# A gated delta-rule layer on eight cores: the gate projection moved into the recurrence, state rows by parity, the coupling product by columns

## Chip, cores, metric

One Trainium2 chip, eight NeuronCores, each with one batch element of 2048 tokens by 1024 channels. The cores exchange nothing. The metric is the device time of the slowest core, in microseconds.

## The reference, cut to what matters

```
x   = layernorm(x)                                  # 2048 x 1024 per core, 16 heads of 64
q,k,v,gate = x Wq', x Wk', x Wv', x Wg'             # beta = sigmoid(x Wb')
alpha = exp(-exp(A_log) * softplus(x Wa' + dt))     # one decay per head and token
q,k normalized per head
per token:  S = alpha S;  delta = (v - k'S) * beta;  S = S + k delta';  y = q'S
ctx = rmsnorm(y, norm_w) * silu(gate)
x   = x + layernorm(ctx Wo' + bo)
x   = x + layernorm(mxfp6(layernorm(x)) mxfp6(Wf)' + bf)
```

Everything is computed in both kernels.

## The kernel before, in words

**First stage.** The tokens are taken in 16 pairs of 64-token windows (128 tokens, loop over `i`). For each pair TensorE turns x (`turn8(s_xn, ...)`), ScalarE copies it out (`spread_x`, line 1108), and then TensorE projects: decay (line 800), k, q, v, beta, gate (`project`, line 743, sixteen 128x512 bf16 matmuls for each weight), through three PSUM banks that rotate over the list `PPK`. Between these it works on the pair before, `j = i - 1`: turns k, q, beta and the scaled copies (lines 733, 769), and multiplies k and q with k (`scores`). Results are written to DRAM by SP: `st_v`, `st_g` (the gate), `st_k2`, `st_kt`, `st_qt`, `st_be`, `st_qk`, `st_a`, and the diagonal blocks `dc`. GpSimd multiplies kd, k2, qd (lines 575 to 583), rounds the FFN weight in `round_w` (lines 566, 568) for i = 3 to 10, then multiplies the gate with norm_w (line 588) and scales the next block of weight (line 595). VectorE evicts and masks; `weight_out` waits for `round_w`, `weight_max` (lines 1414 to 1422) follows, and then the decay chain of the next pair (lines 1468 to 1474). ScalarE loads its function table three times a pair: Ln/Exp, Sigmoid, Silu. The weights themselves are loaded first, by GpSimd's queue, in the order a, k, q, v, b, g, o.

**Recurrence.** 32 windows `w` of eight chunks `c` of eight tokens. A pair `q` of windows has 16 slots (`slot = (w % 2) * 8 + c`). A chunk is a round over three engines: VectorE's `solve` (lines 1574 to 1587), TensorE's `turn_u` (line 915), ScalarE's eviction (line 1220), TensorE's `take_off` for the next chunk (line 925), and after odd chunks a second `take_off` for the rest of the window, which waits for VectorE (`rd`). In that round TensorE's idle time is filled by hand: `post(q, slot, part)` issues the query products, the output projection of the pair before and the FFN of the one before that; and where a slot is not 4 or 11, one or two products whose result nobody reads (line 948, 19 of 128x512 a pair). `close(w)` ends a window: eight transposes (line 966), two copies of 64x512 (`utk`, lines 1356 and 1690), the state products (line 978) by halves of heads, `snew` (line 1696), `remembered(w + 1)` (line 888) and the Y products (line 988). GpSimd computes the 8x8 inverses of window w two windows ahead (`inverses`, lines 642 to 677); its last part is the 4x4 coupling product, row by row: four products and six sums, one of them in place for each column (lines 662, 671, 674, 677). SP loads each window's operands two windows ahead (`load_wide`, `load_kt`, `load_ad`, `load_qt`) and each pair's (`load_v`, `load_state`, `load_g`, `load_x`), in the order of one list, each behind the semaphore that frees its buffer.

After the last window a tail of three pairs' post work remains.

Of the kernel before, what the change touches and what calls it, by code (L numbers as in the profile page):

```python
# [64 lines left out]
class Dry:  # L65
# [15 lines left out]
    "st_v", "st_g", "st_k2", "st_kt", "st_qt", "st_be", "st_qk", "st_a", "dc",  # L81
# [11 lines left out]

# [6 lines left out]

    "ute", "ua", "uh", "xb0", "xb1", "utk0", "ysq", "yrs", "cte", "wor", "ors", "ao", "frs", "xnf", "xde", "ffr", "grs", "bo2",
# [6 lines left out]
def build_program():  # L108
    nc = bass.Bass("TRN2", target_bir_lowering=False)
# [28 lines left out]
    d_g = scratch("sg", (NPAIR, 128, D), BF16)  # L138
# [29 lines left out]
    s_wf = sbuf("wf_", (128, NP * D), BF16)  # L168
    s_b3 = sbuf("b3_", (35, D), BF16)
# [4 lines left out]
    s_w = {m: sbuf("w_" + m, (128, NP * D), BF16, ph0) for m in "kqvbg"}  # L174
# [15 lines left out]
    s_nw = sbuf("nw", (128, DH), F32, ph0)  # L190
# [9 lines left out]
    s_g = sbuf("g_", (128, D), BF16, ph0)  # L200
# [23 lines left out]
    s_are = sbuf("are", (128, 2 * 4096), F32, ph1)  # L224
    s_tx = sbuf("tx_", (128, 2 * 3072), F32, ph1)
    s_bd = sbuf("bd", (128, 4 * 2 * NP * 56), F32, ph1)
    s_s = sbuf("s_", (128, 2 * 512), F32, ph1)
    s_ad = sbuf("ad", (128, 2 * 512), F32, ph1)
# [3 lines left out]
    s_lv = sbuf("lv", (128, 2 * D), BF16, ph1)  # L232
    s_lkt = sbuf("lkt", (128, 2 * 512), F32, ph1)
    s_lqt = sbuf("lqt", (128, 2 * 512), F32, ph1)
    s_lb = sbuf("lb", (128, 2 * 512), BF16, ph1)
    s_bb = sbuf("bb", (128, 256), F32, ph1)
    s_z = sbuf("z_", (128, 512), F32, ph1)
    s_zt = sbuf("zt", (128, 256), F32, ph1)
    s_pd3 = sbuf("pd3", (128, 1792), F32, ph1)
    s_lk2 = sbuf("lk2", (128, 2 * D), F32, ph1)  # L240
    s_lqk = sbuf("lqk", (128, 2 * D), F32, ph1)
    s_lg = sbuf("lg", (128, 2 * D), BF16, ph1)
    s_xr = sbuf("xr", (128, 2 * D), F32, ph1)
    s_uh = sbuf("uh", (128, 2 * 512), F32, ph1)
    s_utk = sbuf("utk", (128, D), F32, ph1)
# [40 lines left out]
    PPK = ["al", "k0", "k1", "q0", "q1", "v0", "v1", "pt", "b0", "b1", "g0", "g1"]  # L286
# [45 lines left out]
    def sync(e):  # L332
        for out, in_ in ((s_idf[:], d_idf), (s_idb[:], d_idb), (s_mask[:], d_mask),
                         (s_mrow[:], d_mrow), (s_lrow[:], d_lrow), (s_reset[:], d_reset),
                         (s_esel[:], d_esel), (s_d8[:], d_d8), (s_hm[:], d_hm), (s_dt[:], d_dt), (s_neal[:], d_alog),
                         (s_nw[:], d_nw.unsqueeze(0).broadcast_to((128, DH)))):
# [42 lines left out]
        def load_state(p):  # L379
            b = p % 2  # L380
            e.dma_start(out=s_lk2[:, b * D:(b + 1) * D], in_=d_k2[p]
                        ).then_inc(*tick("lk2%d" % b, p, 16))
            e.dma_start(out=s_lqk[:, b * D:(b + 1) * D], in_=d_qk[p]
                        ).then_inc(*tick("lqk%d" % b, p, 16))

        def load_g(p):
            b = p % 2
            for w2 in range(2):
                for h2 in range(2):
                    dst = s_lg[h2 * 64:(h2 + 1) * 64, b * D + w2 * 512:b * D + (w2 + 1) * 512]  # L390
                    src = d_g[p, w2 * 64:(w2 + 1) * 64, :].rearrange("t (h g e) -> t g h e", g=2, e=DH)
                    e.dma_start(out=dst.rearrange("p (h e) -> p h e", e=DH), in_=src[:, h2]
                                ).then_inc(*tick("lg%d" % b, p, 16))
# [22 lines left out]
        for i in range(NPAIR + 1):  # L416
            if i == NPAIR:
# [4 lines left out]
                e.wait_ge(*at("ppf", (NPAIR - 1, "g1")))  # L422
# [28 lines left out]
            if i < NPAIR:  # L451
                e.wait_ge(*pp_at(i, "v0"))
# [32 lines left out]
            if i < NPAIR:  # L485
                e.wait_ge(*at("k2", i))
                e.dma_start(out=d_k2[i], in_=s_k2[:]).then_inc(*tick("st_k2", i, 16))
                e.wait_ge(*at("gn", i))
# [20 lines left out]
        for w in range(NW):  # L509
# [16 lines left out]
            if w % 2 == 0:  # L526
                if w + 2 < NW:
                    e.wait_ge(*at("qs", w))
                    load_qt(w + 2)
# [1229 lines left out]
```

## Time and profile before

| | us |
|---|---|
| runs shown | 1565.07, 1577.49, 1602.99; median 1577.49 |
| span of the profiled execution (slowest core) | 1564.8 |
| spans of the eight cores | 1544.8 to 1564.8 |
| PE busy | 1169.5 (75%) |
| DVE busy | 933.1 (60%) |
| ACT busy | 838.4 (54%) |
| POOL busy | 988.8 (63%) |
| DMA | mean 142 GB/s; HBM read 168.49 MB, written 63.96 MB |

Shares over the whole span mix three stages. The chain that ended last goes 45% over PE, 21% over DVE, 10% issue, 7% ACT, 5% POOL. The first stage ends near 543 us, the recurrence starts near 578 and its last window closes near 1496.

### The profile page before, as it was taken

To read this page: it belongs to the slowest core of one execution; us is meant where nothing else is said; L and a number is where in the kernel's file an instruction comes from. 1 tells how busy PE (TensorE), PEld (TensorE's weight loads), DVE (VectorE), ACT (ScalarE), POOL (GpSimd) and SP (SyncE) were. 2 spreads that over 40 slices of the span, in tenths; PEclk is the share of its full clock that TensorE was granted. 3 is DMA by queue.
4 is the path that set the end of the run, shared out by engine and by line. 5 is a ranking of instruction groups with operands and counts; after the bars stand their busy time and mean duration, and the time that the engine had idled before them with its cause. 6 is when DMAs were issued, how large, how long until landed. Compare 5 with 4: busy or idle time off the path is not lost.

```text
span 1564.8 us, 33078 instructions; the slowest of 8 cores (1544.8 to 1564.8 us)
## 1 busy us (share of the span) xinstructions
PE 1169.5 (75%) x10096; PEld 618.4 (40%) x10096; DVE 933.1 (60%) x2404; ACT 838.4 (54%) x2307; POOL 988.8 (63%) x881
## 2 busy tenths in 40 slices
PE   0569888888898627578788787878878878888862
PEld 0234444444444314335344444444434434444420
DVE  1335776776554314446767767767776776776752
ACT  0146556656656413345666665665655666566532
POOL 6103446546232344857888888898898798888522
PEclk9789999999999855575987897797887788789776
DMA  9945445444435497956566856766676576575000
GB/s 154 176 92 183 144 141 177 146 145 159 138 118 178 111 201 158 186 123 144 124 148 141 187 125 160 173 150 152 146 170 140 137 183 152 145 178 118 28 27 27
DMA packets 184692, 222.34 MB, mean 142 GB/s; under 512 B 86819, under 2 KB 107587, under 8 KB 184522
## 3 DMA queue, kind: packets, MB, share of 16 engines
q1 hardware_dynamic: 176570, 207.61, 53.7%
q0 software_dynamic: 7952, 12.62, 5.3%
q8 instruction: 87, 1.43, 0.4%
q14 instruction: 83, 0.68, 0.2%
HBM read 168.49 MB, written 63.96 MB: 149 GB/s over the span
## 4 chain that ended last, share of the span: by engine, by line
PE 45%; DVE 21%; issue 10%; ACT 7%; SPq 6%; POOL 5%; DMA 4%; another core or an unknown queue 1%; DVEq 0%; POOLq 0%; ACTq 0%
PE bank L743 11%; PE bank L1006 7%; PE bank L925 6%; PE bank L948 3%; DMA w_v<-Wv 3%; DVE p_ L1584 3%; DVE p_ L1574 3%; PE bank L978 2%; PE bank L888 2%; PE bank L915 2%; DVE bank L1580 2%; DVE p_ L1578 2%; PE bank L904 2%; DVE cx L1630 2%; SPq L362 2%
## 5 line engine op out<-in xcount | busy, mean ns | idle before, releaser
L925 PE MATMUL bank<-bd,utc 64*64 64x64 f32 (+3 forms) x1280 | 155.6, 324 | 83.7 <-ACT utc L1220 54.6
L1574 DVE TENSOR_TENSOR p_<-tx_,bank 128x128 f32<-128x128 f32 x256 | 72.0, 281 | 237.9 <-PE bank L925 171.8
L1244 ACT ACTIVATE bd<-ad,hm 128x96 f32<-128x96 f32 (+1 forms) x512 | 184.1, 419 | 43.3 <-DMA sqk<-qm_ 31.2
L575 POOL TENSOR_TENSOR kd_<-kh_,gneg_ 128x1024 f32<-128x1024 bf16 x16 | 30.4, 1902 | 245.8 <-PE bank L769 192.3
L925 PEld LDWEIGHTS bank<-bd,utc 128*64 128x64 f32 (+1 forms) x1280 | 85.2, 165 | 188.5 <-issue 186.8
L1220 ACT COPY utc<-bank 64x128 f32<-64x128 f32 x224 | 58.0, 259 | 188.7 <-PE bank L915 188.4
L671 POOL TENSOR_TENSOR pd<-are,tx_ 128x512 f32<-128x512 f32 (+2 forms) x96 | 156.4, 1629 | 0.0
L915 PE MATMUL bank<-idf,u_ 128*64 128x128 f32 x224 | 75.0, 335 | 102.9 <-DVE u_ L1587 91.0
L948 PE MATMUL bank<-wo_,idb 128*128 128x512 bf16 x304 | 124.7, 476 | 0.0
L1230 ACT COPY u_<-bank 128x32 f32<-128x32 f32 x224 | 41.8, 187 | 151.4 <-DVE p_ L1584 146.0
L677 POOL TENSOR_TENSOR tx_<-tx_,pd 128x256 f32<-128x256 f32 x96 | 102.1, 1064 | 13.8
L1006 PE MATMUL bank<-wo_,ct 128*128 128x512 bf16 x256 | 103.5, 472 | 1.4 <-ACT ct L1274 1.4
L1587 DVE TENSOR_REDUCE u_<-p_ 128x32 f32<-128x256 f32 x224 | 94.1, 420 | 7.7
L915 PEld LDWEIGHTS bank<-idf,u_ 128*64 128x64 f32 x224 | 27.7, 124 | 167.0 <-issue 164.9
L1006 PE MATMUL bank<-wf_,ct 128*128 128x512 bf16 x256 | 91.2, 454 | 2.6 <-ACT ct L1280 2.6
L1584 DVE TENSOR_TENSOR p_<-tx_,bank 128x128 f32<-128x128 f32 x256 | 73.5, 287 | 8.8
L588 POOL TENSOR_TENSOR g_<-g_,nw 128x1024 bf16<-128x1024 bf16 x16 | 41.8, 2612 | 57.7 <-ACT g_ L1208 57.7
L687 POOL TENSOR_TENSOR ya<-xq,sm 128x1024 f32<-128x1024 f32 x16 | 30.6, 1912 | 71.6 <-DVE sm L1626 71.6
L904 PE MATMUL bank<-s_,lqt 64*64 64x64 f32 x1024 | 70.7, 278 | 3.4 <-issue 3.4
L1580 DVE TENSOR_REDUCE bank<-p_ 128x32 f32<-128x128 f32 x256 | 73.2, 286 | 0.0
L674 POOL TENSOR_TENSOR tx_<-pd 128x256 f32<-128x256 f32 x96 | 64.5, 672 | 13.8
L1578 DVE TENSOR_TENSOR p_<-tx_,bank 128x128 f32<-128x128 f32 x256 | 71.6, 280 | 0.1
(195 smaller groups left out, 3081.1 us busy)
## 6 DMA issues: line engine op xcount, KB each, us to landing
are<-sdc SPq DMA_DIRECT2D x64, 1024.0 KB, 14.3
x_<-x SPq DMA_DIRECT2D x16, 512.0 KB, 7.2
sk<-k_ SPq DMA_DIRECT2D x16, 512.0 KB, 7.0
skt<-kt_ SPq DMA_DIRECT2D x16, 512.0 KB, 2.8
sqt<-qt_ SPq DMA_DIRECT2D x16, 512.0 KB, 3.6
sa<-am_ SPq DMA_DIRECT2D x16, 512.0 KB, 4.0
sqk<-qm_ SPq DMA_DIRECT2D x16, 512.0 KB, 5.8
lkt<-skt SPq DMA_DIRECT2D x32, 256.0 KB, 15.1
```

The source lines that it names most:

```text
L671: dp = own(e.tensor_tensor(pd, xk[:, :, :, 0:i + 1], row, ALU.mult))
L677: last = e.tensor_tensor(xi, xi, pd[:, :, :, j], ALU.add)
L743: mm = e.matmul(bank[:], s_xt[:, (i % 2) * D + fb * 128:(i % 2) * D + (fb + 1) * 128], w_tile(m, fb, oh), start=(fb == 0), stop=(fb == 7))
L915: e.transpose(P_UT[0:64, 0:128], s_u[:, (c % 2) * 64:(c % 2 + 1) * 64], s_idf[:]).then_inc(*tick("utf", (w, c)))
L925: mm = e.matmul(r[h2 * 64:(h2 + 1) * 64, :, lo * 8:hi * 8], s_utc[0:k1, u0 + h2 * 64:u0 + (h2 + 1) * 64], bd[:, h2, :, (lo - 1) * 8:(hi - ...
L948: e.matmul(P_SU[:], s_idb[:], s_wo[:, n * 512:(n + 1) * 512], start=True, stop=True, skip_group_check=True)
L1006: e.matmul(P_PO[oh][:], s_ct[:, n * 128:(n + 1) * 128], wt[:, n * D + oh * 512:n * D + (oh + 1) * 512], start=(n == 0), stop=False)
L1244: block = e.activation(out=bd[:, :, hp], in_=ad, func=AF.Copy, scale=s_hm[:, hp:hp + 1])
L1574: first = e.tensor_tensor(p1, sq4(t3, 0), row4(r3[:, :, 0:4]), ALU.mult)
L1578: e.tensor_tensor(p2[:, :, :, 0:4], sq4(t3, 16), row4(r3[:, :, 4:8]), ALU.mult).then_inc(*tick("rd", (w, c)))
L1580: first = e.tensor_reduce(out=ua, in_=p1, axis=AX.X, op=ALU.add)
L1584: joined = e.tensor_tensor(p2[:, :, :, 4:8], sq4(t3, 32), row4(ua), ALU.mult)
```

## The change

**Gate.** Its projection leaves the first stage. SP stores the transposed x of each pair instead (`d_xt`, `st_x`), in place of the gate. In the recurrence `load_turned` brings it back, and `gate(p, n0, n1)` issues its sixteen matmuls in slots 0 to 3 of pair p itself, in the banks `P_PO`; the useless products of slots 0 to 3 (2, 1, 2, 1) go. ScalarE loads the Silu table in slot 3 (with a dummy activation), applies Silu to both halves in slot 4, and loads Ln in slot 5. `place_gate` moves the result within SBUF into the layout of the context, four DMAs, for slot 3 of the next pair. norm_w is now the scale of the copy of the transposed context (`cte`). In the first stage x of the next pair is turned between the two halves of beta. Two table loads a pair instead of three there.

**Parity rows.** k2 and qk are loaded by window, even heads in partitions 0 to 63, odd pairs in 64 to 127. `close` has four 128x128 transposes, two copies of 128x256, state products in another order with one bank per parity; `snew`, `fade` and `remembered` go by parity. Within the Y products TensorE waits once for itself (`yh`).

**Coupling by columns.** Four products and three sums, with the same number of elements.

The descriptor scratch is halved (8192 bytes), and SBUF is laid out anew.

```diff
-    nc = bass.Bass("TRN2", target_bir_lowering=False)
+    nc = bass.Bass("TRN2", target_bir_lowering=False, dynamic_dma_scratch_size=8192)
...
+        def load_state(w):
+            b = w % 2
+            for dst, scr, name in ((s_lk2, d_k2, "lk2"), (s_lqk, d_qk, "lqk")):
+                src = bass.AP(scr.tensor, w * 64 * D, [[128, 2], [D, 64], [256, 4], [1, 128]])
+                e.dma_start(out=dst[:, b * 512:(b + 1) * 512], in_=src).then_inc(...)
+        def place_gate(p):
+            e.wait_ge(*at("gs", (p, 1)))
+            if p >= 1:
+                e.wait_ge(*at("ctx", p - 1))
...
         for w in range(NW):
             q = w // 2
+            if w >= 1 and w + 1 < NW:
+                e.wait_ge(*at("yq", w - 1))
+                load_state(w + 1)
...
-            e.wait_ge(*pp_at(i, "g1"))
-            e.tensor_tensor(hd(s_g[:]), hd(s_g[:]), s_nw[:].unsqueeze(1).broadcast_to((128, H, DH)),
-                            ALU.mult).then_inc(*tick("gn", i))
...
+            x0 = own(e.tensor_tensor(onto(0), column(0), coupling(0), ALU.mult))
+            q1 = own(e.tensor_tensor(parts(s_z[:], 1), column(1), coupling(1), ALU.mult))
+            own(e.tensor_tensor(parts(s_px[:, 0:512], 2), column(2), coupling(2), ALU.mult))
+            q3 = own(e.tensor_tensor(parts(s_px[:, 512:768], 3), column(3), coupling(3), ALU.mult))
+            (then three sums: onto(1), onto(2), onto(3))
...
-                for oh in range(2):
-                    project(i, "b", oh)
-                project(i, "g", 0)
+                project(i, "b", 0)
                 if i + 1 < NPAIR:
                     turn8(s_xn, (i + 1, "x"))
-                project(i, "g", 1)
+                project(i, "b", 1)
...
-            if slot not in (4, 11):
+            if slot > 4 and slot != 11:
...
+        def gate(p, n0, n1):
+            for n in range(n0, n1):
+                oh, fb = n // NP, n % NP
+                mm = e.matmul(P_PO[oh][:], s_lt[:, b * D + fb * 128:b * D + (fb + 1) * 128],
+                              s_wg[:, fb * D + oh * 512:fb * D + (oh + 1) * 512], start=(fb == 0), stop=(fb == 7))
+        GATE = (((0, 0), (0, 0), (0, 2)), ((2, 3), (3, 6), (6, 8)), ((8, 9), (9, 11), (11, 12)),
+                ((12, 13), (13, 15), (15, 16)))
...
+                if slot == 3:
+                    e.activation(out=s_sm[:, 216:217], in_=s_eps[:, 0:1], func=AF.Silu)
+                if slot == 4:
+                    for oh in range(2):
+                        e.wait_ge(*at("gf", (q, oh)))
+                        e.activation(out=s_gs[:, oh * 512:(oh + 1) * 512], in_=P_PO[oh][:], func=AF.Silu)
+                if slot == 5:
+                    e.activation(out=s_sm[:, 216:217], in_=s_eps[:, 0:1], func=AF.Ln)
```

## Rows read from the trace of the kernel before

**Rows 1.** Spans of the cores: span, mean granted TensorE clock.

```profile
core 5: 1564.8 us, clock 0.838
```

**Rows 2.** Groups by line, whole span: busy, mean ns, idle before, releasers.

```profile
L677 POOL TENSOR_TENSOR tx_<-tx_,pd 128x256 f32<-128x256 f32 x96 | 102.1, 1064 | 13.8
...
L1574 DVE TENSOR_TENSOR p_<-tx_,bank 128x128 f32<-128x128 f32 x256 | 72.0, 281 | 237.9 <-PE bank L925 171.8 <-POOL tx_ L677 36.0 <-PE bank L888 28.9
```

**Rows 3.** Timeline of PE, first pair: start, duration, idle before and its releaser.

```profile
74.65 5.84 PE L743 MATMUL bank<-w_b,xt_ 128*128 128x512 bf16 x16 [7.57 <-DMA w_b<-Wb]
91.34 3.57 PE L743 MATMUL bank<-w_g,xt_ 128*128 128x512 bf16 x8 [10.84 <-DMA w_g<-Wg]
...
98.03 0.61 PE L800 MATMUL bank<-xt_,wa_ 128*16 128x128 bf16 x8 [0.23 <-ACT xt_ L1108]
```

**Rows 4.** Timelines of PE and of ACT, a plain pair of the first stage.

```profile
446.81 0.61 PE L800 MATMUL bank<-xt_,wa_ 128*16 128x128 bf16 x8 [1.16 <-ACT xt_ L1108]
...
474.73 0.61 PE L800 MATMUL bank<-xt_,wa_ 128*16 128x128 bf16 x8 [1.01 <-ACT xt_ L1108]
...
440.16 1.28 ACT L1202 ACT_TABLE_LOAD   x1 [1.14 <-PE bank L743]
441.45 1.09 ACT L1202 ACTIVATE be_<-bank 128x512 bf16<-128x512 f32 x2
```

**Rows 5.** Timelines of PE, DVE and POOL, pairs that quantize the weight.

```profile
242.59 0.61 PE L800 MATMUL bank<-xt_,wa_ 128*16 128x128 bf16 x8 [1.01 <-ACT xt_ L1108]
271.98 0.61 PE L800 MATMUL bank<-xt_,wa_ 128*16 128x128 bf16 x8 [1.01 <-ACT xt_ L1108]
...
272.37 1.23 DVE L1443 TENSOR_TENSOR fx_<-fv_,fq_ 128x1024 bf16<-128x1024 f32 x1 [5.40 <-POOL fv_ L568]
...
272.37 3.23 POOL L588 TENSOR_TENSOR g_<-g_,nw 128x1024 bf16<-128x1024 bf16 x1 [0.17 <-ACT g_ L1208]
...
150.59 0.18 DVE L1417 TENSOR_SCALAR fq_<-fq_ 128x32 f32<-128x32 f32 x1
...
274.84 0.80 DVE L1417 TENSOR_SCALAR fq_<-fq_ 128x32 f32<-128x32 f32 x1
```

**Rows 6.** Timelines of SP's queue, POOL and ACT at the recurrence's start.

```profile
604.71 3.98 SPq L392 DMA_DIRECT2D lg<-sg  x4
...
630.64 0.72 POOL L645 TENSOR_TENSOR z_<-are,lb 128x256 f32<-128x256 f32 x1 [12.70 <-DMA are<-sdc]
...
635.67 0.86 ACT L1244 ACTIVATE bd<-ad,hm 128x224 f32<-128x224 f32 x2 [12.11 <-DMA ad<-sa]
```

**Rows 7.** Timelines of PE and of ACT, slots 1 to 6 of pair 10.

```profile
1169.21 0.76 PE L925 MATMUL bank<-bd,utc 128*64 128x320 f32 x4 [1.47 <-DVE p_ L1578]
...
1172.97 0.39 PE L915 MATMUL bank<-idf,u_ 128*64 128x128 f32 x1 [1.02 <-DVE u_ L1587]
...
1177.76 0.42 PE L915 MATMUL bank<-idf,u_ 128*64 128x128 f32 x1
...
1173.84 1.44 ACT L1244 ACTIVATE bd<-ad,hm 128x96 f32<-128x96 f32 x5
1176.71 0.19 ACT L1230 COPY u_<-bank 128x32 f32<-128x32 f32 x1 [1.44 <-DVE p_ L1584]
...
1181.74 0.86 ACT L1244 ACTIVATE bd<-ad,hm 128x224 f32<-128x224 f32 x2
1183.53 0.19 ACT L1230 COPY u_<-bank 128x32 f32<-128x32 f32 x1 [0.94 <-DVE p_ L1584]
```

**Rows 8.** Stretches of 4 us, pair 10: busy by engine, PEclk, DMA share, GB/s.

```profile
1166.00:1170.00 4.00, 1.77 (x11) 0.66 (x10) 3.83 (x9) 2.01 (x8) 3.86 (x5) 1.00 1.05 300
...
1174.00:1178.00 4.00, 3.15 (x27) 1.72 (x26) 3.93 (x7) 1.46 (x6) 3.57 (x4) 0.50 1.05 204
...
1194.00:1198.00 4.00, 2.79 (x25) 1.31 (x24) 2.70 (x7) 2.57 (x11) 3.91 (x5) 1.00 0.35 135
```

**Rows 9.** Timeline of ACT, close of a window.

```profile
1188.47 0.58 ACT L1356 COPY utk<-bank 64x512 f32<-64x512 f32 x1 [0.25 <-PE bank L966]
```

More of the change, by code:

```diff
@@ L451, in sync @@
             if i < NPAIR:
+                e.wait_ge(*at("tb", (i, "x")))
+                e.dma_start(out=d_xt[i], in_=s_xt[:, (i % 2) * D:(i % 2 + 1) * D]
+                            ).then_inc(*tick("st_x", i, 16))
                 e.wait_ge(*pp_at(i, "v0"))
@@ L682, in inverses @@
+            e.wait_ge(*x1)
+            x2 = own(e.tensor_tensor(onto(2), onto(2), parts(s_px[:, 0:512], 2), ALU.add))
+            e.wait_ge(*x2)
+            last = e.tensor_tensor(onto(3), onto(3), parts(s_px[:, 512:768], 3), ALU.add)
             last.then_inc(*tick("tx", w))
@@ L882, in remembered @@
             e.wait_ge(*at("vin", w))
-            for hp in range(NP):
-                if w > 0 and hp % 4 == 0:
-                    e.wait_ge(*at("snew", (w, hp // 4)))
+            for hp in (0, 2, 4, 6, 1, 3, 5, 7):
+                if w > 0 and hp < 2:
+                    e.wait_ge(*at("snew", (w, hp)))
                 for h2 in range(2):
@@ L964, in close @@
             for rnd, bank in ((0, P_UT), (1, P_SU)):
-                for n in range(4):
-                    mm = e.transpose(bank[0:64, n * 128:(n + 1) * 128],
-                                     s_uh[:, b * 512 + (rnd * 4 + n) * 64:b * 512 + (rnd * 4 + n + 1) * 64],
-                                     s_idf[:])
+                for n in range(2):
+                    o = b * 512 + (rnd * 2 + n) * 128
+                    mm = e.transpose(bank[:, n * 128:(n + 1) * 128], s_uh[:, o:o + 128], s_idf[:])
@@ new lines, in close @@
+            e.wait_ge(*at("lqk%d" % b, w))
+            for m in range(4):
+                if m % 2 == 0:
+                    e.wait_ge(*at("utk%d" % (m // 2), w))
+                if w + 1 < NW:
+                    if m == 2:
+                        order = ((2, 0), (3, 0), (0, 1), (1, 1), (2, 1), (3, 1))
+                    else:
+                        order = ((m, 0),) if m < 2 else ()
+                    for n, r in order:
+                        bank, r0 = (P_UT, P_SU)[r], r * 64
+                        for h2 in range(2):
+                            o = n * 128 + h2 * 64
+                            mm = e.matmul(bank[h2 * 64:(h2 + 1) * 64, n * 64:(n + 1) * 64],
+                                          s_lk2[r0:r0 + 64, b * 512 + o:b * 512 + o + 64],
+                                          s_utk[r0:r0 + 64, o:o + 64],
+                                          start=(n == 0), stop=True, skip_group_check=True)
+                        if n == 3:
+                            mm.then_inc(*tick("su", (w, r)))
@@ L1018, in post @@
             if q < NPAIR:
+                if slot < 4:
+                    gate(q, *GATE[slot][part])
                 if slot == 3:
@@ L1203, in scalar @@
                                  func=AF.Sigmoid).then_inc(*pp_done(i, "b" + str(oh)))
[L1204 to L1209 removed]
                     if i + 1 < NPAIR and oh == 0:
                         spread_x(i + 1)
[L1214 removed]
+        for name in ("st_v", "st_x", "st_k2", "st_kt", "st_qt", "st_be", "st_qk", "st_a"):
             e.wait_ge(*at(name, NPAIR - 1))
@@ L1248, in fade @@
         def fade(w, rnd):
-            for hp in range(rnd * 4, rnd * 4 + 4):
+            for hp in range(rnd, NP, 2):
                 o = w % 2 * 512 + hp * DH
@@ L1273, in mid @@
                 e.wait_ge(*at("ctf", q - 1))
-                e.copy(s_ct[:].rearrange("p (f w t) -> p w f t", f=NP, w=2),
-                       as_bf(P_SU).rearrange("p (w f t) -> p w f t", f=NP, w=2)).then_inc(*tick("cte", q - 1))
+                e.activation(out=s_ct[:].rearrange("p (f w t) -> p w f t", f=NP, w=2),
+                             in_=as_bf(P_SU).rearrange("p (w f t) -> p w f t", f=NP, w=2), func=AF.Copy,
+                             scale=s_nw[:]).then_inc(*tick("cte", q - 1))
             if q >= 3 and slot == 6:
```

207 lines of the change are left out of this document (97 added, 110 removed), and 6 rows, old and new, of the table SEMS.

## The prediction

> **What bounds the kernel.** I read the cores first: all eight lie within 20 us, and the sum below is made against core 5's profiled span, 1564.8 us [rows 1]. Of the three plain runs one (1565.07) lies at that span, the median (1577.49) is 12.7 above. Then the timelines of each engine and the chain of waits, stage by stage, since three stages have different bounds.
>
> *Pairs of the first stage.* A plain pair repeats every 27.92 us, from one decay projection (line 800) to the next, and TensorE is its bound: ahead of that line it waits 1.01 us for the copy of x, and has little other idle time [rows 4]. The pairs that also quantize the FFN weight (seven of the periods) take 29.4 us [rows 5]. The reader is to see there that the bound is another: VectorE waits 5.40 us for GpSimd's rounding (line 568), then runs weight_out, weight_max and the decay chain, on which TensorE waits in the next pair, which in turn releases GpSimd's kd. TensorE has slack in this loop and the gate is no part of it.
>
> *The first pair* is bound by the weight loads: TensorE waits 7.57 us for Wb, then 10.84 us for Wg, and the second pair starts at 98.03 [rows 3].
>
> *The recurrence* (from about 578 us) is a chain through TensorE, ScalarE and VectorE, eight rounds to a window, about 28.5 us a window, 57 a pair. In slots 1 to 3 VectorE is loaded with the norm of the pair before, so TensorE idles: 1.47 us and 1.02 us ahead of lines 925 and 915 [rows 7]. Behind that idleness its granted clock falls from 1.00 to 0.50 [rows 8], and slots 3 to 6 run at half clock.
>
> **First stage, what is removed.** Sixteen 128x512 matmuls a pair. Eight take 3.57 us at half clock [rows 3], so sixteen take as much at full clock: 0.22 each, 3.5 us. Against that, x of the next pair is now turned between b0 and b1, and VectorE delivers it about 1 us after b0 ends; ScalarE then has one table load (1.28), one sigmoid and the copy of x beside b1, where before it had the same, with Silu, beside g1. So TensorE gains 3.5, keeps a bubble of the same size, and a plain period becomes about 24.5: 3.4 less. On the chain there are two such periods before the weight loop and four behind it.
> - First pair: b0 still starts at 74.65. Eight matmuls at half clock take 3.57 [rows 3], the rest is 0.9 for turning x and some 2.9 for b1, so the second pair starts at about 82.4 and not at 98.03: 15.6 less. The store of x's transpose (256 KB among the loads) could take back 1.4 at 180 GB/s.
> - Two plain periods: 2 x 3.4 = 6.8. (The third already ends on VectorE's loop.)
> - Weight loop: nothing of the gate's matmuls is on it. But VectorE's tiny line 1417 takes 0.80 us while GpSimd's gate product (3.23 us) runs, and 0.18 where it doesn't [rows 5]. That product goes, so six periods give 0.62 each: 3.8. Lower bound 0 (the lock goes to the next product), upper 1.
> - Leaving the loop, the decay chain can come 2 us earlier than TensorE let it before: 2; then four plain periods, one of them with the last turned weight block, 4 x 3.5 = 14.
> Sum 15.6 + 6.8 + 3.8 + 2 + 14 = 42.2 (between 36 and 47). SP's stores at the end of the stage follow from the last v projection without a pause, so the loads of the recurrence shift by as much.
>
> **Start of the recurrence.** Ahead of window 2's loads SP issued the states and gates of two pairs; the second pair's gates alone took 3.98 us to issue [rows 6]. Now the states come by window: 2.5 MB instead of 3.5 and none of the eight scattered gate loads. Behind it GpSimd waited 12.70 us for are and ScalarE 12.11 for ad [rows 6]. Bounds: 0 if bandwidth and not order sets it, 12 if the whole wait goes; I take 6. The first two inverses lie on the path as well, see below.
>
> **Recurrence, each pair.** Sixteen gate matmuls come, six useless ones go: ten more, 2.2 us at full clock, 4.3 at half.
> - Slot 0: two for two. Slot 1: three before the wait of 1.47 us (hidden), two between the remainder product and the next turn: 0.43, of which the turn waited some 0.35 anyway: +0.1. Slot 2: covered by the 1.02 us. Slot 3: three more.
> - Clock: in 1166 to 1170 TensorE was busy 1.77 of 4 us [rows 8]; some three to five matmuls more in and behind it make that about 2.4 to 2.9, as in windows that kept 1.00 (2.79 of 4 in slot 9, same group). I expect the fall to be put off by a slot or two, not gone. In slot 3 the turn then waits for VectorE and no longer for TensorE (-0.5), and the f32 products of slots 3 and 4 save 0.3 a round: -1.2 together, the gate included. If the cover is gone (clock low at once) the pair pays two matmuls in slot 1 and three in slot 3, 5 x 0.43 = 2.2.
> - ScalarE: the Silu table load in slot 3 fits: five expansions end at 1175.28, the load would at 1176.56, the next half copy is at 1176.71. The two Silus (0.6 each) fit in slot 4. The Ln load of slot 5 would end at 1182.60 + 1.28 = 1183.88, the half copy was at 1183.53 [rows 7]: +0.4, and the norm's rsqrt behind it delays VectorE's rounding operations as much. The scaled ct copy: +0.1 (an extra operand; nothing to 0.2). Together +0.5.
> - ScalarE's load stands in the trace as 1.28 us, the sigmoid starting 0.01 us behind it [rows 4]. The Trainium skill ("ScalarE: Activation LUTs", What ACT_TABLE_LOAD costs) adds a drain of 1.38 us, 2.66 for each switch, which speaks against moving two of them into a latency chain: by it the sum would get 2 x 1.4 a pair, some 45 us in all. The row shows no drain, and I go by the row.
> - Close, 31 times: four transposes instead of eight, ScalarE's 64x512 copy of 0.58 [rows 9] becomes 128x256 (about 0.35), VectorE's likewise; but the first state bank now needs both copies. -0.3 each (0 to -0.6): -0.6 a pair. The wait yh inside the Y products and their new order lie under VectorE's solve.
> - GpSimd: ten products and sums become seven with the same 4,096 elements. Three instructions less; at most 3 x 1.06 [rows 2], at least nothing; I take 1.8 a window. Of the 237.9 us that VectorE waits ahead of line 1574, 36.0 are for GpSimd [rows 2], nearly all of it ahead of windows 0 and 2; there the saving is counted in the 6 above, elsewhere it is hidden.
> - SP: load_state waits for yq of the window before and stands ahead of load_wide; before, too, a wait for yq stood ahead of every second one, and GpSimd waited for are only in the first windows [rows 6]. place_gate waits for slot 4's Silu and its data are needed a pair later. No price.
> Sum: +0.1 - 1.2 + 0.5 - 0.6 = about -1.2, over 14 steady pairs (at half clock throughout the first three I expect +1): -14.
>
> **Forecast.** 1564.8 - 42.2 - 6 - 14 = 1502.6 on the profile's scale; with a median that may sit a little above, 1503. Probability 0.6; its own range 1485 to 1522.
>
> **Rivals.**
> - *The gate is paid at half clock.* The idle time in slots 1 to 3 stays VectorE's, the clock falls all the same, each pair pays 2.2 + 0.5 and gains 0.6 at the close: +2.1 x 16 = 34. 1564.8 - 42.2 - 6 + 34 = 1551 at worst, about 1540 if a third of the pairs escape. For it: windows 0 to 6 are at half clock throughout. Against: the busy share of rows 8. Probability 0.2.
> - *The clock holds through slots 3 to 7.* Then four rounds save about 0.7 each beyond what I counted, until VectorE bounds them: -1.5 more a pair, 24 in all, and the start gives its 12: about 1472. The Trainium skill ("TensorE: Matmul & The Clock Gate", What's actually happening) says that the array is throttled by default and activity releases it, which points this way. Against: slot 4 has no filler and few columns. Probability 0.16.
> - *Slower.* ScalarE becomes the bound of slots 3 to 6: both table loads and both Silus lie bare on the chain, 2.56 + 1.2, and all ten matmuls with them at half clock, 4.3: 8.1 a pair, 129 in all, so 1564.8 - 48.2 + 129 = 1645. It decides from 3 us of bare cost a pair on. Against: the gaps in rows 7. Probability 0.04.
>
> **How the numbers follow.** Range 1470 to 1545: it leaves out the slow case and the tails. The measurement can tell about 2%, that is 1546 below the median and 1534 below the span. The forecast, the full-clock case and a third of the half-clock case lie below: faster 0.84; same 0.12; slower 0.04.
>
> **What the changed profile would show.** The second pair's line-800 product at 82 to 84 us; plain periods near 24.5 and weight periods near 28.8 with line 1417's successor at 0.18; the last v projection 42 us earlier; the wait for are and ad in windows 1 and 2 halved; in slots 1 to 3 no idle TensorE over 1 us and a granted clock of 1.00 there to the end of slot 3; close to first product shorter by 0.3. Wrong would be: a weight period still at 29.4, TensorE's turn in slots 2 and 4 waiting for the gate, ScalarE's table load ahead of a waited half copy, or VectorE's first product of a window waiting for GpSimd.

## The result, and the profile after

The changed kernel takes 1728.81 us in the median of four runs (1709.51 to 1752.46), beside 1572.86 for the kernel before in the same session. The ratio is 1.0935, with a 95% interval of 1.0837 to 1.1032. It is slower, by about 150 us, where 62 us faster was forecast. Two of the changed kernel's four runs, the profiled one among them, were in a slower state that the ratio leaves out: the mean of its cores' spans, on which the table below rests, is 1719.8 us, that of the two fast runs 1704.5 and 1703.9. The profiled execution's slowest core is core 3. First the page of the changed kernel: span, busy times, packets, then the chain that ended last, by engine and by line (SPq is time in which SP was issuing DMAs).

```profile
span 1743.1 us, 32706 instructions; the slowest of 8 cores (1700.3 to 1743.1 us)
...
PE 1155.9 (66%) x9872; PEld 600.9 (34%) x9872; DVE 905.7 (52%) x2404; ACT 850.4 (49%) x2355; POOL 966.7 (55%) x769
...
DMA packets 215299, 226.48 MB, mean 130 GB/s; under 512 B 86707, under 2 KB 140243, under 8 KB 215130
...
SPq 56%; PE 16%; DMA 7%; issue 7%; POOL 6%; DVE 5%; ACT 2%; another core or an unknown queue 0%; POOLq 0%; DVEq 0%; ACTq 0%
SPq L385 16%; SPq L363 14%; SPq L349 11%; PE bank L752 9%; SPq L399 6%; DMA w_v<-Wv 3%; DMA out<-xr 3%; SPq L354 2%; DMA are<-sdc 2%; SPq L373 1%; PE bank L742 1%; SPq L420 1%; SPq L368 1%; PE bank L778 1%; PE bank L1023 1%
```

The compute engines have hardly more to do than before: TensorE is busy for 1155.9 us (1169.5 before), VectorE for 905.7 (933.1), GpSimd for 966.7 (988.8), and only ScalarE for more, 850.4 (838.4). The chain has moved. Before, 45% of it lay on TensorE. Now 56% lies on SP's queue, and its longest line is L385, the state load, to which the prediction gave "No price". The bytes rose by only 2%, yet the mean rate fell from 142 to 130 GB/s. More traffic is therefore not the cause. Next the timeline of SP's queue over one stretch: start, duration of the issue, line.

```profile
1115.76 0.86 SPq L373 DMA_DIRECT2D lqt<-sqt  x1
1116.72 0.53 SPq L385 DMA_DIRECT2D lk<-sk  x1
1117.30 12.15 SPq L385 DMA_DIRECT2D lqk<-sqk  x1
1129.55 6.72 SPq L349 DMA_DIRECT2D lb<-sbe  x1
1136.32 1.31 SPq L354 DMA_DIRECT2D are<-sdc  x2
...
1138.74 8.44 SPq L363 DMA_DIRECT2D ad<-sa  x8
```

In this stretch the queue has no idle bracket: SP waits for no engine, it only issues, and falls behind. That holds for the recurrence as a whole. SP's own waits from 600 to 1450 us (total, times, longest), the two largest groups of the kernel before and the only one of the changed one:

```profile
SPq L539 <- PE bank L988: 152.0, 14, 14.6
SPq L521 <- ACT bd L1244: 148.8, 26, 12.3
...
SPq L547 <- DMA out<-xr: 32.9, 10, 3.4
```

All its groups together make 452 us of waiting before, and 33 us after. Before, the same three issues (the 512 KB forms of lk and lqk, then lb) took:

```profile
1106.25 0.33 SPq L381 DMA_DIRECT2D lk<-sk  x1
1106.62 1.03 SPq L383 DMA_DIRECT2D lqk<-sqk  x1
1107.75 0.38 SPq L348 DMA_DIRECT2D lb<-sbe  x1
```

That this is no single slow issue shows in the view of one source line, which gives min/median/max in ns over all its instructions. For the changed kernel, lines 385 and 349:

```profile
L385 SPq DMA_DIRECT2D lk<-sk x32: 499/552/1113, 553.4 to 1615.6; - x32
L385 SPq DMA_DIRECT2D lqk<-sqk x32: 5073/8374/12338, 554.0 to 1616.1; - x32
...
L349 SPq DMA_DIRECT2D lb<-sbe x32: 342/6770/7457, 503.0 to 1597.0; - x32
```

Over the 32 windows the first state load is issued in 0.55 us in the median (1.11 at most), the second in 8.4 (5.1 at least) and the load behind it in 6.8. What the DMA engines do meanwhile shows in stretches of 4 us (the last two columns are DMA share and GB/s), the first ahead of the state loads, the second under them:

```profile
1110.00:1114.00 4.00, 3.47 (x19) 1.10 (x17) 3.76 (x13) 3.02 (x11) 1.59 (x2) 1.00 1.04 207
...
1130.00:1134.00 4.00, 3.99 (x16) 1.48 (x17) 0.65 (x3) 2.88 (x8) 4.00 (x2) 0.50 0.15 38
```

The share falls from 1.04 to 0.15 of 16 engines, which is 2.4 engines, and the rate from 207 to 38 GB/s. At 38 GB/s a state load of 256 KB takes 6.9 us, about what the issue of the load behind it takes. The source of the state load has the outermost dimension 2 (the parity): the first number pair of its access pattern, `[128, 2]`, steps over two halves. The Trainium skill ("DMA: Bandwidth & Descriptors", Rules for kernel authors) says that a DMA whose outermost dimension c is smaller than 16 is confined to at most c engines; by that rule, the trace agrees (2.4 engines, with all other traffic of the stretch in it). Who waits in the end (the view of waits, GpSimd):

```profile
POOL z_ L651 <- DMA are<-sdc: 188.0, 20, 10.9
POOL tx_ L648 <- DMA lb<-sbe: 142.1, 18, 31.1
```

Before, the first of these was 34.9 us in three times, of which [rows 6] have the 12.70.

**By stages.** To see where time went I took four marks on every core from the timelines: the last decay projection (start of its first product), GpSimd's cast of window 2, its cast of window 31, and the end. The table has the mean over the eight cores of one profiled execution each, in us. The kernels from e1 on are those of the experiments.

| kernel | first stage | to window 2 | windows 2 to 31 | to the end | sum |
|---|---|---|---|---|---|
| before | 502.1 | 107.0 | 819.3 | 124.9 | 1553.3 |
| after | 462.3 | 123.6 | 999.3 | 134.6 | 1719.8 |
| e1 split loads | 464.0 | 113.4 | 849.8 | 124.7 | 1552.0 |
| e7 before, by columns | 498.2 | 105.7 | 842.5 | 127.9 | 1574.3 |
| e9 = e1, by rows | 464.2 | 110.6 | 815.6 | 124.7 | 1515.1 |

The first stage is 39.8 us shorter, where 42.2 was forecast. The recurrence (third column) is 180 us longer.

### The profile page after: what moved, and what is told of

Its sections match the earlier page's. It is cut to its first block, busy times and chain, and to the rows that moved or that the text cites. A ratio compares the mean times of both kernels' runs of the same rounds, so it can differ in the third digit from the quotient of the medians.

```text
span 1743.1 us, 32706 instructions; the slowest of 8 cores (1700.3 to 1743.1 us)
## 1 busy us (share of the span) xinstructions
PE 1155.9 (66%) x9872; PEld 600.9 (34%) x9872; DVE 905.7 (52%) x2404; ACT 850.4 (49%) x2355; POOL 966.7 (55%) x769
## 4 chain that ended last, share of the span: by engine, by line
SPq 56%; PE 16%; DMA 7%; issue 7%; POOL 6%; DVE 5%; ACT 2%; another core or an unknown queue 0%; POOLq 0%; DVEq 0%; ACTq 0%
SPq L385 16%; SPq L363 14%; SPq L349 11%; PE bank L752 9%; SPq L399 6%; DMA w_v<-Wv 3%; DMA out<-xr 3%; SPq L354 2%; DMA are<-sdc 2%; SPq L373 1%; PE bank L742 1%; SPq L420 1%; SPq L368 1%; PE bank L778 1%; PE bank L1023 1%
## 5 line engine op out<-in xcount | busy, mean ns | idle before, releaser
L1622 DVE TENSOR_TENSOR p_<-tx_,bank 128x128 f32<-128x128 f32 x256 | 72.3, 282 | 307.9 <-PE bank L931 222.8
L583 POOL TENSOR_TENSOR kd_<-kh_,gneg_ 128x1024 f32<-128x1024 bf16 x16 | 30.4, 1902 | 284.7 <-PE bank L778 228.7
L972 PE MATMUL bank<-idf,uh 128*128 128x128 f32 x128 | 27.9, 358 | 160.7 <-DVE uh L1635 159.4
L651 POOL TENSOR_TENSOR z_<-are,lb 128x256 f32<-128x256 f32 x32 | 24.2, 756 | 188.0 <-DMA are<-sdc 188.0
L1023 PE MATMUL bank<-wo_,ct 128*128 128x512 bf16 x256 | 118.3, 529 | 1.5 <-ACT ct L1306 1.5
L648 POOL CAST tx_<-lb 128x512 f32<-128x512 bf16 x32 | 35.8, 1118 | 142.3 <-DMA lb<-sbe 142.1
L1474 DVE TENSOR_SCALAR mg_<-ya 128x1024 int32<-128x1024 int32 x16 | 11.1, 694 | 161.2 <-POOL ya L696 161.2
L681 POOL TENSOR_TENSOR tx_<-tx_,are 128x1024 f32<-128x1024 f32 x32 | 91.7, 2866 | 4.9 <-POOL tx_ L664 0.4
L954 PE MATMUL bank<-wo_,idb 128*128 128x512 bf16 x208 | 89.5, 500 | 0.0
L1039 PE MATMUL bank<-wg_,lt 128*128 128x512 bf16 x256 | 83.3, 402 | 0.0
L1632 DVE TENSOR_TENSOR p_<-tx_,bank 128x128 f32<-128x128 f32 x256 | 73.5, 287 | 8.8
L972 PEld LDWEIGHTS bank<-idf,uh 128*128 128x128 f32 x128 | 18.4, 181 | 164.1 <-issue 164.1
```

What stands on the lines that cost most here:

```text
L681: x0 = own(e.tensor_tensor(onto(0), column(0), coupling(0), ALU.mult))
L954: e.matmul(P_SU[:], s_idb[:], s_wo[:, n * 512:(n + 1) * 512], start=True, stop=True, skip_group_check=True)
L1023: e.matmul(P_PO[oh][:], s_ct[:, n * 128:(n + 1) * 128], wt[:, n * D + oh * 512:n * D + (oh + 1) * 512], start=(n == 0), stop=False)
```

## The experiments

**e1: the state loads on all engines.** Each load becomes two, one for each parity; bytes, pieces and place in the queue stay.

```diff
-                src = bass.AP(scr.tensor, w * 64 * D, [[128, 2], [D, 64], [256, 4], [1, 128]])
-                e.dma_start(out=dst[:, b * 512:(b + 1) * 512], in_=src
...
+                for par in range(2):
+                    src = bass.AP(scr.tensor, w * 64 * D + par * 128, [[D, 64], [256, 4], [1, 128]])
+                    e.dma_start(out=dst[par * 64:(par + 1) * 64, b * 512:(b + 1) * 512], in_=src
...
```

> The changed kernel with one edit: each window's two state loads (lk<-sk and lqk<-sqk, source [2][64][4][128]) are issued as two DMAs by parity (source [64][4][128]), so that no source has an outermost dimension of 2. The bytes, the 512 B pieces, the place in SP's order and the waits stay. Theory K (a load whose outermost dimension is 2 is served by few DMA engines, and the next DMAs of SP's queue are issued only as those drain: 12.15 us and 6.72 us at one issue where the kernel before had 0.38 to 1.03): the issues fall back to about 1 us, SP waits for its engines again, and the kernel takes about 1500 us (1485 to 1545). Rival theories: the place of the load in SP's order (it stands ahead of load_wide and waits for yq): no change, about 1720; the 512 B pieces (512 to a load): no change or little, 1700 or over; the gate's own work: no change.

Measured: 1562.44 us, ratio 1.003 (1.0004 to 1.0057). This one edit takes 0.0905 of the ratio away, or 141 us, each ratio taken to the kernel before of its own session; by the medians it is 166 us and by the sums of the table 168. The ratio is the one to go by. The same source-line view of e1, lines 386 and 349:

```profile
L386 SPq DMA_DIRECT2D lqk<-sqk x64: 513/596/1100, 562.2 to 1444.1; - x64
...
L349 SPq DMA_DIRECT2D lb<-sbe x32: 326/530/641, 510.1 to 1418.0; - x32
```

The issues are back at 0.6 us although there are twice as many of them. The range was missed: 1562 lies 17 us above it, so a second cause is left.

**e2: half the dose.** Only lk<-sk is split.

> The changed kernel with the load lk<-sk alone split by parity; lqk<-sqk keeps its outermost dimension of 2. Dose. Theory K: about half of the queue's excess stays: between the two, 1580 to 1650 us, with one issue of 6 to 12 us per window left in place of two. A theory by which the number or the size of the pieces counts: near 1720.

Measured in one run: 1599.64 us, inside the range. In the recurrence it needs 872.1 us, between 849.8 (none left) and 999.3 (both). The dose is not linear: one such load a window is mostly absorbed by SP's slack, two are not. SP's waits from 600 to 1450 us show it: 412 us in e1, 138 in e2, 33 in the changed kernel. (Of the remaining runs, e3, e4 and e8 were also made once; the others four times or more.)

**e3: the same loads at another place.**

```diff
-            if w >= 1 and w + 1 < NW:
-                e.wait_ge(*at("yq", w - 1))
-                load_state(w + 1)
...
+            if w >= 1 and w + 1 < NW:
+                e.wait_ge(*at("yq", w - 1))
+                load_state(w + 1)
```

> The changed kernel with load_state (and its wait for yq) moved behind everything else in SP's loop over windows, its source unchanged. The theory that its place in the order holds load_wide up: recovery to about 1500 to 1560 us. Theory K: the queue is full of the same work wherever it stands, so the time stays within 3% of 1720 us.

Measured in one run: 1692.38 us, 1.0 to 1.2% below the changed kernel's runs of 1709.51 and 1712.88 and 2.1% below its median, and its chain again has 58% on SP's queue. The place, and the wait for yq in front of load_wide, carry at most that.

**e4 and e8: the kernel before, given the same fault.** Its k2 and qkm rows are stored interleaved (the rows of the pair's two windows alternate) and loaded once a pair, 512 KB each in pieces of 4 KB; e4 loads them with one DMA whose outermost dimension is 2 (first source below), e8 with two DMAs (second).

```diff
+                src = bass.AP(scr.tensor, p * 128 * D, [[D, 2], [2 * D, 64], [1, D]])
...
+                for w2 in range(2):
+                    src = bass.AP(scr.tensor, p * 128 * D + w2 * D, [[2 * D, 64], [1, D]])
```

> The kernel BEFORE, with nothing of the change but its source's outermost dimension: the rows of k2 and qkm are stored interleaved by parity (two stores of 64 rows in place of one of 128), and loaded once per pair with source [2][64][1024], 4 KB pieces, 512 KB each. Theory K: the next issues of SP's queue take 5 to 15 us as in the changed kernel, and the kernel gets slower, 1600 to 1750 us. If pieces of 512 B are the cause, or the gate: 1565 to 1590 us.

> Control to e4: the same interleaved storing of k2 and qkm (two stores of 64 rows each), but the loads issued as two DMAs by parity, outermost dimension 64. Theory K: the 140 us of e4 are gone, 1555 to 1575 us, with SP's issues near 1 us. If the interleaved stores or rows were the cost in e4: 1650 or over.

Measured, in one run each: e4 1698.05 us, e8 1569.64. In e4 SP's queue shows the pattern of the changed kernel:

```profile
1132.48 3.82 SPq L383 DMA_DIRECT2D lqk<-sqk  x1
1136.39 8.66 SPq L348 DMA_DIRECT2D lb<-sbe  x1
1145.09 9.28 SPq L353 DMA_DIRECT2D are<-sdc  x2
```

With pieces of 4 KB, no gate in the recurrence and the old order of SP, the outermost dimension alone costs 128 us by these times (120 by the means of the cores' spans, 1671.0 against 1551.1). The size and number of the pieces is not the cause.

**e5: against the clock's falls.** In e1 the pairs of the recurrence come in two kinds. Stretches of e1 (the last three columns are granted clock, DMA share, GB/s): a short pair and a long one, with its neighbourhood.

```profile
945.00:1000.00 55.00, 43.89 (x405) 21.70 (x402) 38.38 (x107) 36.93 (x118) 50.78 (x41) 0.85 0.76 163
1000.00:1065.00 65.00, 54.91 (x520) 28.05 (x517) 42.40 (x117) 38.16 (x122) 50.25 (x41) 0.74 0.65 139
```

Inside the first of them, the 8 us in which the clock fell:

```profile
984.00:988.00 4.00, 2.06 (x26) 1.35 (x26) 2.51 (x8) 3.35 (x10) 3.86 (x4) 0.82 1.03 197
988.00:992.00 4.00, 3.13 (x14) 1.25 (x15) 3.20 (x10) 3.10 (x9) 3.83 (x3) 0.50 0.89 194
```

In this short pair slots 0 to 3, now filled with the gate, keep 1.00; TensorE then idles in slots 4 and 5 (busy 2.06 of 4 us) and goes to 0.50. One of its waits there is for ScalarE, whose table load of slot 3 stands directly ahead of the half copy that TensorE needs (one of the signs of being wrong that the prediction had named):

```profile
982.59 1.28 ACT L1353 ACT_TABLE_LOAD   x1
...
984.00 0.17 ACT L1264 COPY u_<-bank 128x32 f32<-128x32 f32 x1
...
984.42 0.27 PE L923 MATMUL bank<-idf,u_ 128*64 128x128 f32 x1 [0.88 <-ACT u_ L1264]
```

In the long pair the fall comes sooner, at 1040 us, where ten of the gate's sixteen products are still to come. What stands ahead of it there and not in the short pair is told by the same rows of both, short pair first:

```profile
975.71 0.32 DVE L1707 SCALAR_TENSOR_TENSOR sm<-sm,sq 128x16 f32<-128x16 f32 x1
976.58 0.76 PE L933 MATMUL bank<-bd,utc 128*64 128x320 f32 x4 [0.15 <-DVE p_ L1628]
...
1036.39 2.86 POOL L683 TENSOR_TENSOR tx_<-tx_,are 128x1024 f32<-128x1024 f32 x1
1036.58 2.70 DVE L1707 SCALAR_TENSOR_TENSOR sm<-sm,sq 128x16 f32<-128x16 f32 x1
1039.82 0.76 PE L933 MATMUL bank<-bd,utc 128*64 128x320 f32 x4 [2.53 <-DVE p_ L1628]
```

VectorE's product of 16 elements a partition takes 0.32 us in the short pair and 2.70 in the long one, where it ends together with the longest instruction of GpSimd's new coupling product. VectorE's next work is late by that, TensorE idles 2.53 us, and behind that its clock is at 0.64 from 1040 to 1044 us and then at 0.50. The experiments e7 and e9 below come back to this.

e5 puts products there, and six in the first stage's weight pairs.

```diff
+            for n in range({3: 1, 4: 2, 5: 2, 6: 1, 11: 2, 12: 1}.get(slot, 0)):
+                e.matmul(P_UT[:], s_idb[:], s_wo[:, n * 512:(n + 1) * 512], start=True, stop=True,
+                         skip_group_check=True)
...
+                if i - 1 in FW and i < NPAIR:
+                    bank = pp(i, "q1")
+                    for n in range(6):
+                        e.matmul(bank[:], s_idb[:], s_xt[:, (i % 2) * D:(i % 2) * D + 512], start=True, stop=True)
```

> e1's kernel with useless products more, in two places: nine 512-column products a pair in slots 3, 4, 5, 6, 11 and 12 of the recurrence (behind the coupling product of the round, into the bank of the turned u), and six ahead of the turn of beta in the first stage's weight pairs, where TensorE stands 3.2 us. Nothing else moves. Theory C (what eats the rest of the gain is TensorE's clock, which falls to 0.50 once the engine has idled in slot 5 or 11, and in the weight pairs behind the 3.2 us): the weight periods go from 30.3 to 28.8 us (9 us in all), and the pairs of the recurrence go from a mix of 54.9 and 64 us to nearly all 55 (up to 50 us in all): 1505 to 1535 us. Rival (idling is not what lowers the clock, or the pairs of 64 us are bound elsewhere): the products add work, 1562 to 1585 us.

Measured: 1544.09 us, ratio 0.991 (0.9877 to 0.9943). That misses the range: of up to 50 us in the recurrence about half came, and the 9 us of the first stage not at all. The recurrence went from 849.8 to 825.0 us, but the first stage from 464.0 to 478.8, because the six products stood behind a wait of 3.71 us for the second q bank and came on top of it.

**e6: the gate's price.** Fourteen of its sixteen products a pair are left out and the old useless ones put back.

> e1's kernel with fourteen of the gate's sixteen products a pair left out (only the last of each half is computed, so the gate's values are wrong) and with the useless products of slots 0 to 3 put back as in the kernel before: what is left of the change is the state by parity rows, the coupling by columns, the rest of the gate's path, and the first stage without the gate. The prediction's terms (slot 1 +0.1, clock -1.2 a pair) say that the gate is nearly free in the recurrence: 1560 to 1575. If its products are paid (ten more at half clock, 2.2 to 4.3 us in each of 16 pairs): 1495 to 1530.

Measured: 1563.7 us, ratio 1.0013 (0.998 to 1.0045); e1 had 1.003 (1.0004 to 1.0057). The eight products that e1 has more cost nothing that can be measured. This says nothing of the rest of the gate's path (Silu, table loads, `place_gate`), which e6 keeps.

**e7: the coupling by columns, alone, in the kernel before.** The edit is the change's own `column`, `coupling`, `parts` and `onto`.

> The kernel BEFORE with the coupling product by columns (seven instructions in place of ten, same elements), nothing else. By the prediction it is hidden under VectorE's work except in the first windows: ratio 0.997 to 1.000. A rival: GpSimd's strided broadcast forms are slower and the inverse is later: 1.005 or over.

Measured: 1584.38 us, ratio 1.0167 (1.0141 to 1.0194): the rival. Groups by line of e7, GpSimd from 620 to 1440 us, three of the seven instructions:

```profile
L674 POOL TENSOR_TENSOR tx_<-tx_,are 128x1024 f32<-128x1024 f32 x28 | 80.2, 2864 | 4.0
L675 POOL TENSOR_TENSOR z_<-tx_,are 128x768 f32<-128x768 f32 x28 | 62.0, 2216 | 0.0
L679 POOL TENSOR_TENSOR tx_<-tx_,z_ 128x768 f32<-128x768 f32 x28 | 55.4, 1979 | 0.0
```

and, over the whole span, two lines of VectorE:

```profile
L1673 DVE TENSOR_TENSOR cx<-yb,lg 128x1024 bf16<-128x1024 f32 x16 | 32.1, 2007 | 0.2 <-DVE yb L1665 0.2
L1659 DVE SCALAR_TENSOR_TENSOR sm<-sm,sq 128x16 f32<-128x16 f32 x16 | 21.9, 1368 | 2.0 <-DVE sm L1657 0.5
```

The seven means add up to 11.99 us a window. In the kernel before, the ten of the rows add up to 10.97 (141.9 + 93.2 + 58.8 us over 29 windows, and 0.84 for the first). So the columns are longer, not 1.8 us shorter. And VectorE is busy 954.2 us instead of 933.1 with the same 2404 instructions. Its lines with the same work before:

```profile
L1671 DVE TENSOR_TENSOR cx<-yb,lg 128x1024 bf16<-128x1024 f32 x16 | 25.4, 1589 | 0.2 <-DVE yb L1663 0.2
L1657 DVE SCALAR_TENSOR_TENSOR sm<-sm,sq 128x16 f32<-128x16 f32 x16 | 10.4, 647 | 2.0 <-DVE sm L1655 0.5
```

A product of 16 elements a partition takes 1.37 us in the mean instead of 0.65. The rows of e1 above show it stretched to the end of the GpSimd instruction beside it. The Trainium skill ("SBUF — State Buffer", SBUF: two separate sides) describes a port pair that VectorE and GpSimd share, held by one of them for a whole instruction while the other blocks; the stretched lines fit that, though no run here isolates it.

**e9: rows again, in e1.** The change's coupling is replaced by the loop of the kernel before, its temporaries laid into one tile of 1536.

> e1's kernel with the coupling product by rows again, as in the kernel before (ten instructions a window in place of seven; the longest 2.03 us instead of 2.87). e7 says that the columns cost the kernel before 23 us of its recurrence: VectorE's small operations of the norms wait longer behind the longer GpSimd instructions (its line sm<-sm,sq went from 0.71 to 1.35 us), and GpSimd's own 11.99 us a window stand against 10.97. If that holds here too: 1530 to 1545. If the cost belongs to the kernel before alone: 1558 to 1566.

Measured: 1533.31 us, ratio 0.9809 (0.977 to 0.9849), 29 us below e1. The same line sm<-sm,sq is at 0.39 us (1.18 in e1), and the mean granted clock of the cores at 0.864 to 0.887 (0.819 to 0.843 in e1). The coupling by columns is the second cause.

**e11 and e13: total or length?** e11 cuts the three longest instructions of e7 in two; e13 adds one useless GpSimd product of 128x384 a window to e9.

> e7's kernel (the kernel before with columns) with its three longest instructions (128x1024 of 2.87 us, the two of 128x768) cut in two each: ten instructions of at most 1.55 us. If what costs is the length of one GpSimd instruction that VectorE's small operations stand behind, VectorE's busy time falls back from 954 to about 935 us and the ratio from 1.017 to 1.000 to 1.008. If it is GpSimd's total (now longer still, by about 1 us a window): 1.017 or over.

> e9's kernel (coupling by rows) with one useless GpSimd product of 128x384 more behind each window's inverse, about 1 us, so that GpSimd's total per window is that of the coupling by columns, while none of its instructions is longer than before. If the columns cost by GpSimd's total: about e1's time, ratio 0.995 to 1.005 (e9 0.981). If they cost by what VectorE stands behind (longer instructions at the places where its small operations fall): 0.980 to 0.987.

Measured: e11 1.0133 (1.0078 to 1.0189), between the two expectations, with VectorE busy for 946.1 us, between them too; the interval overlaps e7's (1.0141 to 1.0194), so e11 doesn't tell the two apart. e13 0.9879 (0.9827 to 0.9931), also between, its interval reaching into the second; its recurrence is 831.9 us, 16 above e9's where the columns are 34 above. By the ratios e13 brings back a third of what the columns cost, by the recurrences half. Its useless product takes 0.83 us in the mean, less than the 1.2 by which the coupling's means add up to more in e1 than in e9. So GpSimd's longer total carries a part of the cost, and this doesn't say how large a one: the intervals of e9 and e13 overlap too. How the cost divides into total, length and place stays open.

**e10, e12 and e14: the useless products, once the coupling is by rows.** e10 has both sets (in the first stage eight, ahead of the first q projection), e12 only those of the recurrence, e14 only those of the first stage.

> The version that the runs point to: e1's split loads, the coupling by rows (e9), the nine useless products a pair of e5 in the recurrence, and in the weight pairs eight useless products ahead of the first q projection, into its own bank (in e5 they stood behind a wait for the second q bank and only added 2.7 us to a period). If the three add up (e1 1562, -23, -16, and weight periods of 29 us or under in place of 30.3, -9): 1510 to 1525. If the clock and the columns are one and the same gain: 1530 to 1545.

> e10's kernel without the useless products of the first stage: only the nine a pair in the recurrence stay. It tells the two fills apart. On e10's undisturbed die the weight periods were 28.5 to 28.8 us where e9 has 30.1 to 30.7, about 9 us over seven periods. If the stage's end carries through: e12 is 6 to 10 us above e10, 1520 to 1528, ratio 0.975 to 0.979. If the first stage's gain is lost at the start of the recurrence: the same as e10, ratio 0.971.

> e10's kernel without the nine useless products a pair in the recurrence: only the eight in the first stage's weight pairs stay. By e12 (0.981, as e9) the products in the recurrence bring nothing once the coupling is by rows, so this is e10's ratio again, 0.969 to 0.974. If e10's gain needed both: 0.976 to 0.981.

Measured: e10 1516.59 us, ratio 0.971 (0.9679 to 0.9742), the fastest of all. e12 1532.18, 0.9811 (0.9772 to 0.985). e14 1532.55, 0.9825 (0.9779 to 0.9872). e12 lies above both of its expectations, e14 just above the second of its own, with an interval that reaches into it. Each set alone brings nothing over e9 that can be measured, both together 1%. In the first stage the effect is plain. The timeline of TensorE in a weight pair of e10, core 5:

```profile
218.87 1.89 PE L823 MATMUL bank<-xt_,idb 128*128 128x512 bf16 x8
...
223.95 0.61 PE L738 MATMUL bank<-idb,be_ 128*128 128x128 bf16 x8 [1.46 <-ACT kq_ L1195]
224.48 1.89 PE L748 MATMUL bank<-w_q,xt_ 128*128 128x512 bf16 x8
```

in the kernel before (first row) and in the changed kernel:

```profile
252.56 0.61 PE L733 MATMUL bank<-idb,be_ 128*128 128x128 bf16 x8 [0.31 <-ACT kq_ L1154]
...
260.18 0.61 PE L742 MATMUL bank<-idb,be_ 128*128 128x128 bf16 x8 [3.19 <-ACT kq_ L1192]
260.71 3.32 PE L752 MATMUL bank<-w_q,xt_ 128*128 128x512 bf16 x8
```

With 3.19 us of idling ahead of it the second q projection takes 3.32 us, with 1.46 us it takes 1.89. Most periods are 28.8 us instead of 30.3, and e14's first stage is 7.5 us shorter than e9's. But e14's recurrence, which has e9's instructions, took 828.1 us in its profiled execution and e9's 815.6. One execution's recurrence can't be read to better than some 12 us, here or in the table, so why e10 gains 16 us over e12 and e14 stays open.

**e15: the gate once more, with rows.**

> e9's kernel with fourteen of the gate's sixteen products a pair left out (its values are wrong) and the useless products of slots 0 to 3 put back, as e6 did to e1. The prediction's recurrence was 10 us a run faster than e9 shows. If the gate's ten products more are what eats that: 10 us or more below e9, ratio 0.974 or less. If the gate is free here too, as in e6: 0.978 to 0.985.

Measured: 1543.35 us, ratio 0.9875 (0.9812 to 0.9938), above both expectations and no faster than e9 (0.9809, with overlapping intervals). Its mean granted clocks are 0.817 to 0.834, e9's 0.864 to 0.887. Here too the gate's products cost nothing; as a filling of slots 0 to 3 it keeps the clock up at least as well as the useless products.

## Why the prediction was wrong

The step that failed is the one on SP: "load_state waits for yq of the window before and stands ahead of load_wide ... No price." I counted its waits and its bytes, and not the form of its source. With the load split (e1) most of the distance between forecast and result is gone, and e2, e4 and e8 show the cause from three sides. None of the rivals was this one; the slow rival looked at ScalarE.

Point by point, in the order of the sum:

**First stage, -42.2: near it, -39.8 on the mean of the eight cores, but in part by luck.** On core 3 the second pair's decay product starts at 83.37 (82.4 forecast; the forecast's own terms add up to 82.0), and a plain period is 24.6 us (24.5). Over the cores it starts 18.8 us earlier than before (96.6 to 77.8), of which 4.0 were there already at the first pair's (it starts anywhere from 34 to 46 us on the cores of the kernel before), and 14.8 came behind it (15.6 forecast). With those 4.0 and a third plain period that fell by 3.0 us, which the forecast had left to VectorE's loop, two misses are made up for: the weight loop (next point), and the 2 us for leaving it, which didn't come. TensorE's and VectorE's timelines of the changed kernel, two plain pairs and one weight pair:

```profile
417.68 0.61 PE L809 MATMUL bank<-xt_,wa_ 128*16 128x128 bf16 x8
442.27 0.61 PE L809 MATMUL bank<-xt_,wa_ 128*16 128x128 bf16 x8
```

```profile
253.69 0.18 DVE L1465 TENSOR_SCALAR fq_<-fq_ 128x32 f32<-128x32 f32 x1
```

**Weight loop, -3.8: wrong sign, +2.1 over the seven periods.** The tiny line fell to 0.18 as foreseen, but most periods are 30.3 to 30.4 us and not 28.8: with the gate's products gone TensorE idles 3.19 us where it had idled 0.31, and loses 1.4 to 1.7 us in the next projection, which runs at half clock. Where it kept the clock, the period was 28.5 to 28.8, the number forecast. "TensorE has slack in this loop and the gate is no part of it" missed that the gate's products had kept TensorE from idling.

**Start of the recurrence, -6: not there.** It is +16.6 after, +6.4 in e1, +3.6 in e9. Which wait took this back wasn't tried.

**The gate in slots 0 to 3, +0.1 and -1.2 a pair.** No cost is found in e6 and e15, so the rival "the gate is paid at half clock" falls. "Put off by a slot or two, not gone" is what e1's short pair shows, with the fall in slots 4 and 5. Its long pair shows the clock falling about as early as before, behind 2.53 us of idling where the rows have 1.47, with the longest instruction of the columns standing over it. The 1472 us of the rival "the clock holds through slots 3 to 7" were reached by no run, not even by e10 with its useless products.

**ScalarE's table loads and the close** weren't measured alone. In e1 the load of slot 3 stands as 1.28 us (982.59 to 983.87), with an activation ending 0.02 us ahead of it and another starting 0.02 us behind it, so the 1.4 us more for each load, some 45 us in all, which the prediction had set against its sum, isn't there. In e9 all terms of the recurrence together are -3.7 us, where -14 was summed; the difference is within what one execution can tell.

**GpSimd, 1.8 us a window saved, "hidden": wrong in size, sign and cover.** In e7 it is 1.0 us a window longer, and costs 23 us in the kernel before (842.5 against 819.3) and 34 in the changed one (849.8 against 815.6). I priced it by the number of instructions (3 x 1.06) and gave no price to VectorE beside it.

**SP, no price:** after less e1, 150 us in the recurrence, 10 at its start, 10 at its end.

The pieces, as differences of neighbouring versions, add up by construction; their sizes are the finding. By the sums of the table: forecast was 62 below the kernel before; e9 is 38 below, so 24 us are terms that did not come; the columns are 37 (e1 less e9), the two-engine loads 168 (after less e1): 229 in all, and after stands 166.5 above, which is 229 from the forecast. By the ratios, each to the kernel before of its own session, the same pieces are smaller: 32 us of terms that did not come (0.9603 forecast, 0.9809 in e9), 35 for the columns and 141 for the loads, 208 in all.

## What to carry to other kernels

Read the source of every new or changed DMA for its outermost dimension before pricing anything else: 2 there turned two cheap 256 KB loads into a stall of the whole queue, and splitting the load into two DMAs cured it. A queue that never idles in the trace, with issue times of microseconds, is the sign. When an edit takes work from TensorE or rearranges GpSimd, price what the neighbour does in that time: TensorE's clock behind a new idle stretch, and VectorE's small operations beside longer GpSimd instructions.

## What the runs showed of the hardware

- Under loads whose outermost dimension was 2 the core's DMA moved 38 GB/s at a share of 0.15. The first of two such loads was not itself slow to issue (0.55 us); the one behind it paid (8.4 us median, up to 12.3), and the 128 KB load behind that (6.8 us).
- The stall depends on the dose more than linearly: one such load a window costs 28 us (mean spans of e2 and e1, 1580.4 and 1552.0), two cost 168 by the same measure and 141 by the ratios. SP's waits fell from 412 to 138 to 33 us: the cost came where they ran out.
- A VectorE product of 16 elements a partition averaged between 0.39 (e9) and 1.37 us (e7), by what GpSimd ran beside it; a single one took 0.32 us beside short instructions and 2.70 inside one of 2.86.
- A switch of ScalarE's function table took 1.28 us in all, with 0.02 us on either side of it (e1).
- A higher mean granted clock is not a shorter kernel: e12 was granted 0.893 to 0.913 and e9 0.864 to 0.887, at the same time (1532.18 and 1533.31 us). The useless products that raise it seem to cost about what it gives back.
